# Dummy matrix products in the first stage, and a different split of the row dots and low parts between TensorE, VectorE and ScalarE

### What is the reference?

```python
# per graph: x [2048, 512] f32, adj [2048, 2048] int32 (with the diagonal set)
h = relu(layernorm(x))                       # no weights
s_src = h @ w_src                            # [2048]
s_dst = h @ w_dst                            # [2048]
scores = leaky_relu(s_src[:, None] + s_dst[None, :] + attn_b, 0.2)
scores = where(adj + eye == 0, -inf, scores)
out = x + softmax(scores, axis=-1) @ h
```

### Which lines change?

TURNED becomes tiles 0 to 7 (it was 0, 1, 2, 3, 5, 7, 9), so TensorE makes eight pairs of dots, and VectorE 8 and 8 where it made 9 and 9. PE_LO grows from 4 tiles to 6 and DVE_LO shrinks from 6 pairs to 5. ScalarE makes h_hi of pair 5 ahead of block 0, and h_hi of pair 0 behind the openings. GpSimd issues the adjacency of block 0 behind the scalars of pairs 2 to 5 (it was 3 to 6). TensorE gets dummy products of 512 columns into acc_rest: 18 at its start, 3 in each step of the dots, 2 behind each low part.

```diff
-    TURNED = [0, 1, 2, 3, 5, 7, 9]
+    TURNED = [0, 1, 2, 3, 4, 5, 6, 7]
-    PE_LO = [12, 13, 14, 15]
-    DVE_LO = [0, 1, 2, 3, 4, 5]
+    PE_LO = [10, 11, 12, 13, 14, 15]
+    DVE_LO = [0, 1, 2, 3, 4]
-    SUM_S_AT = {1: (0, 1), 2: (K, K + 1, K + 2), 3: (2 * K, 2 * K + 1, 2 * K + 2, 2 * K + 2)}
-    H_HI_ORDER = [6, 7, 0, 1, 2, 3, 4, 5]
-    H_LO_AT = {0: 2, 1: 3, 2: 4, 3: 5}
-    H_HI_AT = {0: 4, 1: 5}
+    SUM_S_AT = {1: (), 2: (K, K + 1, K + 1, K + 2), 3: (2 * K, 2 * K + 1, 2 * K + 2, 2 * K + 2)}
+    H_HI_ORDER = [5, 6, 7, 0, 1, 2, 3, 4]
+    H_LO_AT = {0: 2, 1: 3, 2: 4}
+    H_HI_AT = {0: 4}
+        filler = gated[:, 0, 0, :]
@@ gpsimd
-                if 3 <= k < 3 + G:
-                    load_adj(0, k - 3)
+                if 2 <= k < 2 + G:
+                    load_adj(0, k - 2)
@@ scalar
-                if t in (3, 5, 7, 9, 11, 13, 15):
-                    take_turned((3, 5, 7, 9, 11, 13, 15).index(t))
-                if t in (5, 7, 9, 11, 13, 15):
-                    take_dots((5, 7, 9, 11, 13, 15).index(t))
+                if t % 2 == 1:
+                    take_turned(t // 2)
+                if t % 2 == 1 and t > 1:
+                    take_dots(t // 2 - 1)
+            high_part_of_h(5)
+            take_dots(len(TURNED) - 1)
             high_part_of_h(6)
-            take_dots(len(TURNED) - 1)
+            take_s_row(0)
             high_part_of_h(7)
-            high_part_of_h(0)
-            take_s_row(0)
+            low_part_of_h(0)
             open_pair(0, 4)
             open_pair(0, 5)
-            low_part_of_h(0)
+            low_part_of_h(1)
+            low_part_of_h(2)
             open_pair(0, 6)
-            low_part_of_h(1)
+            low_part_of_h(3)
+            high_part_of_h(0)
+            low_part_of_h(4)
             high_part_of_h(1)
-            low_part_of_h(2)
...
-            low_part_of_h(3)
+            low_part_of_h(5)
@@ vector
+            nc.vector.memset(filler, 0.0).then_inc(filler_ready, 1)
...
-            sum_dot(4, 0)
-            sum_dot(6, 0)
+            sum_dot(8, 0)
             make_masks(0, 0)
-            sum_dot(8, 0)
             open_pair(0, 0)
+            sum_dot(9, 0)
             sum_dot(10, 0)
+            open_pair(0, 1)
             sum_dot(11, 0)
-            open_pair(0, 1)
@@ tensor
+            def fill(count):
+                for _ in range(count):
+                    nc.tensor.matmul(acc_rest[:, :], ident_h[:, 0, :], filler, start=True, stop=True)
             pe.wait_ge(consts_ready, CONSTS)
+            pe.wait_ge(filler_ready, 1)
+            fill(18)
             spread_first_rows()
             pe.wait_ge(columns_loaded, 16)
             for k in range(len(TURNED) + 1):
                 if k < len(TURNED):
                     turn_h(k)
+                if k == 0:
+                    pe.wait_ge(spread_taken, 1)
                 if k > 0:
                     sum_dots(k - 1)
+                fill(3)
             spread_s(0)
-            for m in range(3):
+            for m in range(5):
                 sum_h_lo(m)
+                fill(2)
             pe.wait_ge(searched, 5)
             keep_clock(3)
             turn_best(0)
             keep_clock(4)
             spread_gate(0)
-            sum_h_lo(3)
+            sum_h_lo(5)
```

More of the change, by code:

```diff
@@ L142, in gnn_layer @@
         best_ps = turn_ps[:, :, :].rearrange("p w i -> p (w i)").bitcast(F16)[:, 0:C].rearrange("p (w i) -> p w i", w=W)
+        filler_ready = sem("filler_ready")
         columns_loaded = sem("columns_loaded")
```

### What does the profiler show before the change?

How to read it: one execution, slowest core, us unless ns; L and a number is a source line. 1 busy time by engine, 2 the same in 40 slices (tenths; PEclk the granted TensorE clock), 3 DMA queues, 4 the chain that set the end, 5 groups by cost and what they waited for, 6 DMA issues and landing times.

```text
span 227.5 us, 4525 instructions; the slowest of 8 cores (226.9 to 227.5 us)
## 1 busy us (share of the span) xinstructions
PE 206.6 (91%) x1717; PEld 120.1 (53%) x1717; DVE 185.0 (81%) x327; ACT 142.6 (63%) x206; POOL 21.5 (9%) x57
## 2 busy tenths in 40 slices
PE   0669988796998999999998999999999999999993
PEld 0469953353554555555554555555555555555551
DVE  0797899899999996999999789999987699762005
ACT  3398788479998665684995594867746375542000
POOL 2468840000000000000000000000000000000000
PEclk9999999997999999999999999999999999999999
DMA  5898999999964131112000002100000012000004
GB/s 121 269 325 134 148 163 154 130 175 170 174 122 76 21 57 38 40 55 94 3 1 0 3 0 95 73 19 3 1 3 1 23 72 92 3 0 3 0 0 184
DMA packets 7097, 17.33 MB, mean 76 GB/s; under 512 B 803, under 2 KB 803, under 8 KB 7076
## 3 DMA queue, kind: packets, MB, share of 16 engines
q0 software_dynamic: 2304, 8.39, 23.2%
q1 hardware_dynamic: 4624, 8.65, 12.0%
q10 hardware_dynamic: 148, 0.01, 0.0%
HBM read 21.24 MB, written 4.19 MB: 112 GB/s over the span
## 4 chain that ended last, share of the span: by engine, by line
PE 49%; DVE 27%; issue 9%; ACT 2%; DVEq 1%; ACTq 0%
PE acc L799 14%; PE acc L798 14%; PE acc L797 14%; DVE prob_lo L629 4%; DVE best L548 4%; DVE score L615 3%; DVE h_lo L514 3%; DVE gated L602 3%; DVE dot_junk L508 3%; DVE mask L526 2%; PE acc_rest L810 2%; PE acc_rest L814 2%; PE acc_rest L812 2%; DVE x_sb L653 1%; DVE open_d L535 1%
## 5 line engine op out<-in xcount | busy, mean ns | idle before, releaser
L797 PE MATMUL acc<-h_hi,prob_hi 128*128 128x460 f16 x256 | 92.0, 359 | 0.9 <-DVE prob_lo L622 0.9
L799 PE MATMUL acc<-h_hi,prob_lo 128*128 128x460 f16 x256 | 92.1, 360 | 0.0
L798 PE MATMUL acc<-h_lo,prob_hi 128*128 128x460 f16 x256 | 92.1, 360 | 0.0
L408 ACT ACTIVATE prob<-score,dots 128x512 f32<-128x512 f32 x64 | 43.8, 718 | 37.1 <-DVE score L615 36.7
L615 DVE SCALAR_TENSOR_TENSOR score<-s_row,d_steep,gated 128x512 f32<-128x512 f32 x64 | 45.3, 748 | 1.5 <-DVE gated L595 0.2
L629 DVE SCALAR_TENSOR_TENSOR prob_lo<-prob,prob_hi 128x1024 f16<-128x1024 f32 x31 | 37.8, 1219 | 7.2 <-ACT prob_hi L423 7.2
L423 ACT ACTIVATE prob_hi<-prob 128x1024 f16<-128x1024 f32 x31 | 32.8, 1057 | 11.3 <-PE acc L799 8.8
L799 PEld LDWEIGHTS acc<-h_hi,prob_lo 128*128 128x128 f16 x256 | 25.0, 97 | 25.4 <-issue 0.7
L797 PEld LDWEIGHTS acc<-h_hi,prob_hi 128*128 128x128 f16 x256 | 24.9, 97 | 20.5 <-DVE prob_lo L622 1.4
L798 PEld LDWEIGHTS acc<-h_lo,prob_hi 128*128 128x128 f16 x256 | 24.9, 97 | 19.0 <-issue 0.7
L370 ACT ACTIVATE open_d<-mask,dots 128x512 f16<-128x512 f16 x48 | 31.0, 708 | 0.1
(11 more groups left out here) (70 smaller groups left out, 174.7 us busy)
## 6 DMA issues: line engine op xcount, KB each, us to landing
mask<-in_adj POOLq DMA_DIRECT2D x16, 512.0 KB, 12.6
x_sb<-in_x SPq DMA_DIRECT2D x8, 512.0 KB, 10.2
out<-x_sb SPq DMA_DIRECT2D x16, 256.0 KB, 2.1
w_src_b<-in_w_src SPq DMA_DIRECT2D x1, 256.0 KB, 11.4
score<-in_w_dst ACTq DMA_DIRECT2D x1, 2.0 KB
score<-in_b ACTq DMA_DIRECT2D x1, 0.0 KB
w_sb<-in_w ACTq DMA_DIRECT2D x1, 4.0 KB, 7.1
```

What stands on the lines that cost most here:

```text
L408: nc.scalar.activation(prob[:, q % 2, half, :], score[:, q % 2, half, :], ACT.Exp, bias=dots[:, j, 0:1]).then_inc(prob_ready, 1)
L797: nc.tensor.matmul(out_main, p_hi, hi[:, 0:MAIN], start=start, stop=False)
L798: nc.tensor.matmul(out_main, p_hi, lo[:, 0:MAIN], start=False, stop=False)
L799: last = nc.tensor.matmul(out_main, p_lo, hi[:, 0:MAIN], start=False, stop=stop)
```

### What were the times without the change?

| | |
|---|---|
| time, median of 3 runs | 230.07 us (229.86 to 230.39) |
| the profiled execution: time, and span of its slowest core | 229.36 us, 227.5 us |
| busy over the span: TensorE, VectorE, ScalarE, GpSimd | 206.6, 185.0, 142.6, 21.5 us |
| chain of work that ended last: TensorE, VectorE, issue, ScalarE | 49%, 27%, 9%, 2% of the span |
| VectorE, 45 to 65 us: busy | 19.85 of 20 us |
| ScalarE, 50 to 65 us: busy | 14.75 of 15 us |
| TensorE, 130 to 220 us: busy | 90.0 of 90 us |
| VectorE, h_lo of two tiles; ScalarE, h_hi of two tiles; ScalarE, h_lo of one tile | 1.22, 1.05, 0.59 us |
| first product of block 0 begins | 45.31 us |

### Faster or slower?

Slower: a run takes 1.3% more time than it did.

The kernel got slower. The changed kernel took 233.07 and 233.74 us where the kernel before took 229.86 to 230.39 us (median 230.05); the ratio is 1.013, 95% interval 1.0088 to 1.0173, so the loss is clear of the noise and smaller than 2%. Two further executions, of 242.22 and 241.49 us, are left out of the ratio: in them two or three scattered cores showed a mean granted clock of 0.922. They bring the median of all four to 237.62 us, and no trace of such an execution of this kernel was taken.

The account below looks back on a forecast made before the run. TensorE was taken to bound blocks 1 to 3, with the change acting before, in the first stage and block 0. Terms +0.2 - 1.3 - 0.2 = -1.3 us gave 228.8 us, 8 in 10 between 226.6 and 231.2 us.

Parts of the forecast that it names:

- The dummies lift TensorE to 2.4 GHz, a step costs 1.9 us: First stage: three dummies cost 0.64 us, the old step about 1.23 us; together under the 2.5 us GpSimd needs per pair.
- The last pair is normalised as before: First stage: GpSimd's own work only changes order, so the last pair is normalised at 26.45 us as before.
- The wait of 0.95 us for the last dots goes, and block 0 starts 0.2 us later, 0.4 at most: Before block 0: dots about 1 us earlier end ScalarE's wait, but h_hi of pair 5 (1.05 us) fills it; +0.2 us.
- Block 0 gives back 1.5 us: Block 0: 1.3 us off TensorE's 4.1 us of waits for low parts, perhaps 0.2 us from dropped h_lo of pair 5.
- The strongest way to a slower end, dummies that do not hold the clock: First stage: steps cost 3.75 us, eight end up to 10 us late, 240 us; brief fall 231 to 232; slower 0.18.

### Why was the prediction wrong?

The main cause of the measured outcome, 233.1 and 233.7 us where the kernel before took 230.05 us: between the last normalised pair and the first product of block 0 the changed kernel takes 21.4 to 22.7 us on seven of eight cores, where the kernel before takes 18.9 to 19.2 us. There TensorE's clock fell from 2.4 to 1.2 GHz, and both the new low parts and the dummies are then paid at half speed. On the one core whose clock held the same way took 19.3 us. About 1.7 us of it is the new split at 1.2 GHz: with all dummies left out of the changed kernel this way took 20.7 us and the kernel 231.9 us, ratio 1.006. At 2.4 GHz, with the dummies kept out of the way, it took 19.2 to 19.5 us. The remaining 0.7 to 2.0 us is the dummies in TensorE's queue. On the slowest core the last pair also began 1.1 us later than on the slowest core before. Against these stand 1.1 us won behind the first product.

- **The dummies lift TensorE to 2.4 GHz, a step costs 1.9 us.** The lift is right: on core 5 three dummies took 0.65 us and a step 1.9 us from 12 us on. That it lasts is the step that failed. TensorE became faster than GpSimd's pace and idled 0.3 to 1.0 us in a step for ScalarE's copy; on core 5 the granted clock read 1.00 up to 25 us, 0.71 to 30 us, 0.50 to 35 us, and only one core kept it throughout the stretch that counts. In the Trainium skill, "TensorE: Matmul & The Clock Gate", section "What's actually happening", the low clock is the default state and activity releases it; by that rule, the trace agrees in so far as the fall came behind idling on these cores and six dummies a step, without idling, kept the clock. What exactly tips it was not shown: one core fell behind a single wait of 0.33 us and another held through waits of 0.60 and 0.75 us, and with the dummies put into the kernel before TensorE of one core was busy all the time from 15 to 30 us at a granted clock of 0.50. The opposite reading, a limiter that answers too much work on all cores, was tested as far as dummies of zeros can: with six dummies a step instead of three the granted clock stayed at 1.00 on all eight cores from 5 to 50 us. In the Trainium skill, "TensorE: Matmul & The Clock Gate", section "Seeing it yourself", a peak-current limiter takes a die to 13/16 of the clock once three of its cores run dense products. Here no stretch stood at 0.81 on all the cores of a die, and with real numbers on all eight cores of the changed kernel, TensorE busy for 68.6 of 70 us, the granted clock was 1.00 from 80 to 150 us.
- **The last pair is normalised as before.** It began at 25.7 to 27.5 us where the trace before had 25.9 to 26.5 us. The earlier adjacency, taken as a change of order only, is not free: made alone, it took the kernel from 230.53 to 231.4 us, ratio 1.0032 (1.0013 to 1.0052), and in the trace of that kernel, on the seven cores whose x was in time, all of it lay ahead of the last pair. On the slowest core of the changed kernel GpSimd's power, by which it makes the scale of a pair, took 1.25, 1.12 and 1.20 us for the last three pairs, where the slowest core before has 0.73, 1.13 and 0.72 us. It is not the only source: with the dummies left out and the adjacency put back the last pair still began at 25.7 to 27.4 us, and the kernel took 232.1 us.
- **The wait of 0.95 us for the last dots goes, and block 0 starts 0.2 us later, 0.4 at most.** True where the clock held: on the one such core of the changed kernel the wait is gone and the way is 19.3 us, 0.1 to 0.4 us over the kernel before. That core spanned 227.4 us, as it did before: its later last pair (27.1 us) and the longer way used up the 1.1 us won behind. On core 5 the same wait is 1.28 us and two more, 1.03 and 0.69 us, stand behind it. Term: +0.2 us forecast, about +3 us measured.
- **Block 0 gives back 1.5 us.** The mechanism is right and the size a little large: everything behind the first product takes 180.8 to 181.2 us instead of 182.0 to 182.3 us, 1.1 us less, in every kernel with the new split and in none without it.
- **The strongest way to a slower end, dummies that do not hold the clock.** It named this mechanism, but priced a fall of a few steps at 231 to 232 us, under the 233.1 and 233.7 us measured, and gave it too little weight: the rows before showed the clock low with TensorE busy all the time, and so were no evidence that a sparser queue with three dummies would keep it high. It also priced the dummies only as the pace of ScalarE, not as work ahead of the source row and the low parts.

The runs give no sign that the change would have won had the clock held everywhere. With five dummies in the early steps and none ahead of the last dots, the source row and the low parts, the way was 19.2 to 19.5 us on the four cores whose clock held. The best of them spanned 226.8 us and the other three 228.3 to 228.7 us, by a last pair that began at 27.6 to 28.1 us, where the slowest core of the kernel before has 227.5 us. The kernel took 232.0 us, ratio 1.0062, no less than with no dummies at all (231.9 us, ratio 1.006). And the dummies alone, put into the kernel before, took it to 236.5 us, ratio 1.0272: at 1.2 GHz a step with them costs 3.66 us, and TensorE instead of GpSimd sets the pace.

The two executions of 242.22 and 241.49 us belong to the change too. Of the 18 executions of the three kernels with the new split and dummies, six took 235.8 to 242.2 us. Of the 39 executions of the kernel before none took more than 231.3 us. Of the 22 without dummies (the new split twice, the earlier adjacency alone) one did take as long, 238.1 us, and there a core's last pair of x came at 29 us. In the two of 241 to 242 us the slow cores had a mean granted clock of 0.922, which by an estimate from the clock and their spans of 240 us is some 37 us at 1.2 GHz, where core 5 of the trace, with 0.970, has some 14 us.

What stays open: where in those executions the clock was low, what tips the clock on one core and not on another, and how much of the earlier adjacency's cost is x landing later and how much is GpSimd.

### What carries over to other kernels?

In this kernel dummy products held TensorE's clock on every core only where they filled the time that the faster engine then idled; count them for the step at the high clock, and price them at the low clock, since a fall makes each one twice as long in a queue where real work stands behind. Put none between a wait and the work that the critical path takes from TensorE. On eight cores ask what the unluckiest core does: seven good cores gain nothing. And ask what the engine ahead of the critical wait does when only its order changes, as GpSimd's did here.

### What did the runs show of the hardware that was not expected?

- The granted clock can read 1.00 where TensorE runs at 1.2 GHz: in the kernel before, on a core whose mean granted clock is 1.000, products of 512 fp16 columns stood 0.43 us apart at 32.85 us and 0.22 us apart at 36.95 us. The spacing of equal products is the surer reading.
- The same kernel on eight cores gives eight clocks: with three dummies a step one core held 2.4 GHz from 15 us on, and the others fell at times spread over 20 to 28 us and rose again between 32 and 38 us.
- With the adjacency issued one pair earlier, single cores got their last pair of x 3 to 11 us late: VectorE took it up at 21.25 us on core 0 of the changed kernel, at 23.19 us on core 4 with five dummies and at 29.1 us on core 1 with the adjacency alone, where the trace before has 17.6 to 18.2 us. Whether the adjacency is the cause was not shown; of the traces with the adjacency at its old place, the new split without dummies has 17.7 to 19.7 us and the dummies alone 18.5 to 20.1 us.
- The power by which GpSimd makes the scale of a pair, 128x2 fp32, took 0.7 to 0.8 us in most steps and 1.05 to 1.66 us in others, these in every trace and only from 19.6 us on.
